# Graph attention loop: the window match moves from VectorE to ScalarE, the product goes behind the running sums, and VectorE's sum of features and gathered rows waits for a pause that ScalarE keeps after each landing

## The diff under test

In layer 1's loop ScalarE makes the match as relu(1 - abs(column - place)), with a table of negated places that VectorE writes once (it lies where layer 0's weights were). VectorE's step now runs forward scan, backward scan, addition to the window's sums, product, sum of features and rows. ScalarE waits for the gather's landing, makes two one-column copies, one after the other, and the second releases VectorE's sum. Eight unused rows of `idx_t` and their memset go, and the semaphores of the two layer norms are shared.

```diff
+        rel_minus = w_t
+        far = oh0[:, 0, :, :]
...
             def step(i, k, live):            # ScalarE
...
+                if live(2):
+                    g, b = group(i, k, 2), k % 2
+
+                    if live(3):
+                        act.wait_ge(oh_done, g)
+                    for j in range(LANES):
+                        nc.scalar.activation(far[:, j, :], iota_w[:, :], ACT.Abs,
+                                             bias=rel_minus[:, bass.ds(g, 1), j:j + 1].rearrange("p a j -> p (a j)")) \
+                          .then_inc(far_done, 1)
+                    act.wait_ge(far_done, (g + 1) * LANES)
+                    if live(4):
+                        act.wait_ge(sums_done, g - 1)
+                    nc.scalar.activation(oh[:, b, :, :], far, ACT.Relu, bias=one_col[:, 0:1], scale=-1.0) \
+                      .then_inc(oh_done, 1)
                 if live(2):
                     g, c = group(i, k, 2), (k - 2) % 4
...
                     nc.scalar.activation(head, head, ACT.Copy, scale=fac[:, c:c + 1]).then_inc(rescaled, 1)
+                if live(0):
+
+                    act.wait_ge(m_ready[k], (i + 1) * 16 * LANES)
+                    if live(1):
+                        act.wait_ge(landed, group(i, k))
+                    nc.scalar.copy(pause[:, 0:1], one_col[:, :]).then_inc(paused, 1)
+                    act.wait_ge(paused, group(i, k) + 1)
+                    nc.scalar.copy(pause[:, 1:2], pause[:, 0:1]).then_inc(landed, 1)
                 if live(2):
                     g, b = group(i, k, 2), k % 2
...
             def step(i, k, live):            # VectorE
...
-                    if live(4):
-                        dve.wait_ge(sums_done, g - 1)
-                    window_match(oh[:, b, :, :], i, k, 2, oh_done)
-
                     dve.wait_ge(scan_done, g + 1)
...
-                if live(3):
-                    b = (k - 3) % 2
-
-                    dve.wait_ge(exp_done, group(i, k, 3) + 1)
-                    nc.vector.tensor_tensor(ec[:, b, 1, :, :], m[:, (k - 3) % SLOTS, :, :],
-                                            ec[:, b, 0, :, :], ALU.mult).then_inc(mul_done, 1)
                 if live(4):
                     g, b = group(i, k, 4), k % 2
...
                                             .rearrange("p (q w) -> p q w", q=2), ALU.add).then_inc(added, 1)
+                if live(3):
+                    b = (k - 3) % 2
+
+                    dve.wait_ge(exp_done, group(i, k, 3) + 1)
+                    nc.vector.tensor_tensor(ec[:, b, 1, :, :], m[:, (k - 3) % SLOTS, :, :],
+                                            ec[:, b, 0, :, :], ALU.mult).then_inc(mul_done, 1)
                 if live(0):
 
-                    dve.wait_ge(m_ready[k], (i + 1) * 16 * LANES)
+                    dve.wait_ge(landed, group(i, k) + 1)
                     dve.wait_ge(ea_loaded[k], (i + 1) * 16)
```

More of the change, by code:

```diff
@@ L109, in gnn_kernel @@
         tiny_col = sb("tiny_col", [P, 1])
+        one_col = sb("one_col", [P, 1])
+        pause = sb("pause", [P, 2])
         warm = sb("warm", [P, 1])
@@ L124, in gnn_kernel @@
         hi_g = sb("hi_g", [G, GROUP], BF16)
-        idx_t = sb("idx_t", [P, G + SLOTS, LANES])
+        idx_t = sb("idx_t", [P, G, LANES])
         rel_t = sb("rel_t", [P, G, LANES])
@@ L210, in gnn_kernel @@
         window_cols = sem("window_cols")
-        spares_ready = sem("spares_ready")
         eps_ready = sem("eps_ready")
@@ L263, in gnn_kernel @@
         x1_done = sem("x1_done")
[L264 to L268, removed]
         h2_done = sem("h2_done")
@@ L284, in gnn_kernel @@
         fall_done = sem("fall_done")
+        rel_turned_over = sem("rel_turned_over")
+        far_done = sem("far_done")
+        paused = sem("paused")
+        landed = sem("landed")
         fac_done = sem("fac_done")
@@ L575, in _ @@
                            allow_small_or_imprecise_dtypes=True).then_inc(window_cols, 1)
-            nc.gpsimd.memset(idx_t[:, G:G + SLOTS, :], 0.0).then_inc(spares_ready, 1)
             def norm_last(c, ch, shift_sem, raw_sem, last_sem):
@@ L644, in _, with normalize @@
         def _(act):
-            def normalize(stat_sem, std_sem, shift_sem, done, left):
+            def normalize(turn, done, left):
                 def deviation(c):
                     a0, a1 = CHUNKS[c][0], CHUNKS[c][-1] + 1
-                    act.wait_ge(stat_sem, a1)
+                    act.wait_ge(aggr_done, turn * NBLK + a1)
                     nc.scalar.activation(std[:, a0:a1], meanvar[:, a0:a1, 1], ACT.Sqrt,
-                                         bias=eps_col[0:NP_, 0:1]).then_inc(std_sem, 1)
+                                         bias=eps_col[0:NP_, 0:1]).then_inc(std_done, 1)
                 deviation(0)
@@ L656, in normalize @@
                         deviation(c + 1)
-                    act.wait_ge(shift_sem, c + 1)
+                    act.wait_ge(shift_done, turn * NCH + c + 1)
                     for a in ch[:len(ch) - left]:
@@ L664, in _ @@
                    .then_inc(lists_loaded, 16)
-            act.wait_ge(eps_ready, 2)
+            act.wait_ge(eps_ready, 3)
             nc.scalar.activation(warm[:, :], eps_col[:, :], ACT.Sqrt)
@@ L673, in _ @@
                    .then_inc(lists_loaded, 16)
-            normalize(aggr_done, std_done, shift_done, h_done, 1)
+            normalize(0, h_done, 1)
             act.dma_start(w_sb[:, :], mlp_w).then_inc(w_loaded, 16)
@@ L699, in _ @@
             nc.scalar.activation(warm[:, :], eps_col[:, :], ACT.Sqrt)
-            normalize(aggr1_done, std1_done, shift1_done, h2_done, 0)
+            normalize(1, h2_done, 0)
             nc.scalar.activation(warm[:, :], eps_col[:, :], ACT.Exp)
@@ L770, in _ @@
             act.wait_ge(acc_zero, 1)
+            act.wait_ge(rel_turned_over, 1)
             act.wait_ge(base_ready, 1)
@@ L997, in _ @@
             nc.vector.memset(tiny_col[:, :], TINY).then_inc(eps_ready, 1)
+            nc.vector.memset(one_col[:, :], 1.0).then_inc(eps_ready, 1)
             nc.vector.memset(dst_g[LATE_ROWS:G, :], -1).then_inc(lists_set, 1)
@@ L1000, in _, with norm_stats, norm_scale @@
             nc.vector.memset(w_g[LATE_ROWS:G, :], 0.0).then_inc(lists_set, 1)
-            def norm_stats(c, ch, stats_sem, aggr_sem):
+            def norm_stats(turn, ch):
                 for a in ch:
-                    nc.vector.bn_stats(stats[:, a, :], xs[0:NP_, a, :]).then_inc(stats_sem, 1)
-                dve.wait_ge(stats_sem, ch[-1] + 1)
+                    nc.vector.bn_stats(stats[:, a, :], xs[0:NP_, a, :]).then_inc(stats_done, 1)
+                dve.wait_ge(stats_done, turn * NBLK + ch[-1] + 1)
                 for a in ch:
-                    nc.vector.bn_aggr(meanvar[:, a, :], stats[:, a, :]).then_inc(aggr_sem, 1)
-            def norm_scale(c, ch, std_sem, rstd_sem, shift_sem):
+                    nc.vector.bn_aggr(meanvar[:, a, :], stats[:, a, :]).then_inc(aggr_done, 1)
+            def norm_scale(turn, c, ch):
                 a0, a1 = ch[0], ch[-1] + 1
-                dve.wait_ge(std_sem, c + 1)
-                nc.vector.reciprocal(rstd[:, a0:a1], std[:, a0:a1]).then_inc(rstd_sem, 1)
-                dve.wait_ge(rstd_sem, c + 1)
+                dve.wait_ge(std_done, turn * NCH + c + 1)
+                nc.vector.reciprocal(rstd[:, a0:a1], std[:, a0:a1]).then_inc(rstd_done, 1)
+                dve.wait_ge(rstd_done, turn * NCH + c + 1)
                 nc.vector.scalar_tensor_tensor(out=shift[:, a0:a1], in0=meanvar[:, a0:a1, 0], scalar=-1.0,
                                                in1=rstd[:, a0:a1], op0=ALU.mult, op1=ALU.mult) \
-                  .then_inc(shift_sem, 1)
+                  .then_inc(shift_done, 1)
             def lists_to_float():
@@ L1035, in _ @@
                 dve.wait_ge(chunk_loaded[c], 16)
-                norm_stats(c, ch, stats_done, aggr_done)
+                norm_stats(0, ch)
                 if c >= 1:
-                    norm_scale(c - 1, CHUNKS[c - 1], std_done, rstd_done, shift_done)
+                    norm_scale(0, c - 1, CHUNKS[c - 1])
                 if c == 1:
                     lists_to_float()
-            norm_scale(NCH - 1, CHUNKS[-1], std_done, rstd_done, shift_done)
+            norm_scale(0, NCH - 1, CHUNKS[-1])
             def turned(bank):
@@ L1046, in _ @@
             dve.wait_ge(src_turned, 1)
-            nc.vector.tensor_copy(idx_t[:, 0:G, :], turned(ps_mt[:, 0, :])).then_inc(idx_ready, 1)
+            nc.vector.tensor_copy(idx_t[:, :, :], turned(ps_mt[:, 0, :])).then_inc(idx_ready, 1)
             dve.wait_ge(rel_turned, 1)
@@ L1055, in _ @@
             dve.wait_ge(idx_ready, 1)
-            nc.vector.tensor_scalar(to_spare[:, :, :], idx_t[:, 0:G, :], -1.0, spare[:, 0:1], ALU.mult, ALU.add) \
+            nc.vector.tensor_scalar(to_spare[:, :, :], idx_t[:, :, :], -1.0, spare[:, 0:1], ALU.mult, ALU.add) \
               .then_inc(spare_ready, 1)
@@ L1105, in _ @@
             dve.wait_ge(idx0_ready, G)
```

(10 more changed lines are left out.)

## What the kernel has to compute

```python
h = jnp.maximum(_layernorm(x), 0.0)
x = x + (h + 3 * segment_sum(edge_weight[:, None] * h[dst], src, n)) / 4      # layer 0
h = jnp.maximum(_layernorm(x), 0.0)
m = h[src] + edge_attr                                                          # layer 1
mx = segment_max(m, dst, n)
ex = exp(m - mx[dst])
a = ex / segment_sum(ex, dst, n)[dst]
agg = segment_sum(m * a, dst, n)
x = x + relu(agg @ mlp_w.T + mlp_b) * scale + h
```

## Where the time went without the edit

| what | value |
|---|---|
| time, median of three | 1489.92 us |
| profiled execution: its time, its span | 1485.18 us, 1483.3 us |
| busy PE / DVE / ACT / POOL | 985.0 / 771.9 / 367.7 / 1133.1 us |
| first and last sum of features and rows (L1224) | 863.5 and 1440.3 us |
| forward scan L1193, backward scan L1201, match L1066 | 1277, 1274, 420 ns each |
| product L1208, sum of features and rows L1224 | about 670, 694 ns each |
| ScalarE: copy L710, exponential L740 | 586, 597 ns each |
| ScalarE: drop L719, factor L724, rescale L733 | 295, 203, 298 ns each |
| indirect DMA of the gather L631 on POOL, x416 | 1073 ns each |
| VectorE's sum L1224 waited for the gather's DMA | 75.4 us in 90 waits |
| VectorE's match L1066 waited for TensorE's sums | 54.3 us in 86 waits (860 to 1400 us) |

### Its profile

The page is one execution under the profiler, slowest core; times in us unless marked ns, Lnnn a source line. Parts: engine busy times, 40 slices in busy tenths (PEclk is TensorE's granted clock), DMA queues, the critical chain, the costliest instruction groups (busy, mean ns, idle before and its releaser), DMA issues.

```text
span 1483.3 us, 20237 instructions
## 1 busy us (share of the span) xinstructions
PE 985.0 (66%) x5003; PEld 720.6 (49%) x5003; DVE 771.9 (52%) x2180; ACT 367.7 (25%) x816; POOL 1133.1 (76%) x873
## 2 busy tenths in 40 slices
PE   3766666666666666666620047888888888888876
PEld 2544444444444444444410036666666666666654
DVE  6633333333333333332342357777777777777774
ACT  3311111111111111111100323333333333334333
POOL 4888888888888888888887467777777777777741
PEclk9955555555555555555555569999999999998987
DMA  9444444444444444445454523333333333333311
GB/s 298 56 40 39 39 39 40 40 38 39 40 39 39 40 40 40 38 39 85 45 86 60 133 72 98 96 97 90 96 94 92 96 93 94 95 91 97 91 36 45
DMA packets 124675, 106.35 MB, mean 72 GB/s; under 512 B 18306, under 2 KB 103780, under 8 KB 124128
## 3 DMA queue, kind: packets, MB, share of 16 engines
q0 software_dynamic: 73216, 54.58, 28.0%
q1 hardware_dynamic: 50608, 50.68, 11.8%
q10 hardware_dynamic: 816, 0.70, 0.2%
HBM read 66.98 MB, written 38.91 MB: 71 GB/s over the span
## 4 chain that ended last, share of the span: by engine, by line
PE 28%; DMA 24%; POOL 22%; issue 11%; DVE 11%; DVEq 2%; ACT 2%; ACTq 0%; POOLq 0%; SPq 0%
DMA side_table<-msg,idx 23%; POOL side_table L605 19%; PE ps_sum L899 11%; DVE mx L1201 7%; PE ps_b L885 6%; PE ps_b L883 3%; PE ps_cap L875 3%; POOL msg L631 2%; DVEq L376 2%; PE ps_b L826 1%; PE ps_mt L846 1%; PE ps_cap L863 1%; DVE oh L1066 1%; ACT mix L693 1%; ACT hs L659 1%
## 5 line engine op out<-in xcount | busy, mean ns | idle before, releaser
L605 POOL DMA_INDIRECT side_table<-msg,idx x416 | 660.9, 1589 | 146.1 <-issue 93.7
L631 POOL DMA_INDIRECT msg<-h_table,idx_t x416 | 446.6, 1073 | 136.7 <-issue 126.2
L846 PE MATMUL ps_mt<-equal,ohw 128*64 128x128 f32 x832 | 192.3, 408 | 167.8 <-issue 145.6
L846 PEld LDWEIGHTS ps_mt<-equal,ohw 128*64 128x64 f32 x832 | 154.7, 214 | 253.1 <-issue 253.1
L826 PE MATMUL ps_b<-hwin,mix 64*128 64x128 f32 x832 | 204.1, 419 | 74.8 <-ACT mix L693 74.8
L1100 DVE TENSOR_TENSOR idx<-away,idx_t 128x4 int32<-128x4 f32 x104 | 17.0, 163 | 450.7 <-POOLq L604 450.0
L826 PEld LDWEIGHTS ps_b<-hwin,mix 64*128 64x128 f32 x832 | 175.2, 309 | 114.3 <-ACT mix L693 84.9
L899 PEld LDWEIGHTS ps_sum<-oh,ec 128*128 128x128 f32 x1664 | 207.3, 196 | 45.3 <-issue 43.1
L899 PE MATMUL ps_sum<-oh,ec 128*128 128x64 f32 x1664 | 200.6, 275 | 0.0
L693 ACT COPY mix<-ps_mt 64x512 f32<-64x512 f32 x104 | 60.2, 579 | 375.2 <-PE ps_mt L846 375.2
L1201 DVE TENSOR_TENSOR_SCAN mx<-ps_cap,mx 128x511 f32<-128x511 f32 x104 | 132.5, 1274 | 0.0
(11 more groups left out here) (122 smaller groups left out, 946.6 us busy)
## 6 DMA issues: line engine op xcount, KB each, us to landing
m<-in_edge_attr_dram SPq DMA_DIRECT2D x103, 256.0 KB, 2.8
side_table<-m SPq DMA_DIRECT2D x4, 1664.0 KB, 8.2
side_table<-msg,idx POOLq DMA_INDIRECT x416, 3.3
msg<-h_table,idx_t POOLq DMA_INDIRECT x416
hwin<-h_table SPq DMA_DIRECT2D x104, 32.0 KB, 2.1
side_in<-side_table SPq DMA_DIRECT2D x12, 256.0 KB, 4.4
h_table<-hs SPq DMA_DIRECT2D x12, 224.0 KB
xs<-in_x_dram SPq DMA_DIRECT2D x6, 256.0 KB, 6.9
```

The costliest lines, as they stand in the source:

```text
L605: nc.gpsimd.indirect_dma_start(side_tables[t][:, :], bass.IndirectOffsetOnAxis(ap=idx0[:, k, j:j + 1], axis=0), msg[:, k, j, :], None, com ...
L631: nc.gpsimd.indirect_dma_start(gathered[:, g % LANDING, j, :], None, h2_table[:, :], bass.IndirectOffsetOnAxis(ap=rows[:, g, j:j + 1], axi ...
L846: mm = pe.matmul(ps_mt[0:WINDOW, b, j * P:(j + 1) * P], ohw[:, b, j, :], equal[:, b, j, :], start=True, stop=True)
```

## On the chip

The edit cost 4.5% of the run time.

The changed kernel takes 1555.89 us (median of four, 1552.76 to 1559.75) beside 1488.80 us: a ratio of 1.0454, 95% interval 1.0418 to 1.0491. It is slower by 67 us; 1500 had been forecast, 1460 to 1522. The profiled executions span 1557.9 and 1483.3 us; they lie 75 us apart where the medians lie 67 apart.

What follows compares the result with a forecast made beforehand. The prediction took a ring over two groups through ScalarE's match and pause to bound the loop: 5.6 to 5.85 us a group where 5.57 stood, so 0.1 us more a group, about 10 us in all: 1500 us, between 1460 and 1522.

Steps and rivals of the forecast that it cites:

- the old ring: Loop before the change: backward scan, TensorE's sums, VectorE's match, without slack, 5.57 us a group; moving the match removes it.
- the new ring: Loop after the change, through TensorE, ScalarE's match and pause, VectorE's sum and scans: 11.2 to 11.7 us for two groups.
- the term for TensorE: In the loop's ring over two groups, backward scan to the end of TensorE's transposes: 4.46 us.
- the way to a faster kernel: In the loop, ScalarE's activations overlap, ring under 5.4 us, GpSimd sets 5.3 us a group, about 1462 us; faster: chance 0.38.

## Review

### Why the kernel became 67 us slower, and where the prediction failed

**The main cause.** The change put five activations (1.6 us) on ScalarE ahead of the pause that releases VectorE's next sum. That closed a ring of waits over two groups: backward scan, TensorE up to its transposes, ScalarE's copy, match, drop, factor, rescale and pause, VectorE's sum and two scans. At full clock a turn takes 11.4 us, 5.7 a group, and it leaves TensorE idle for 1.71 us in every second group. In 27 of 41 such turns of two groups TensorE's granted clock then fell from 1.00 to 0.50 (from 2.4 to 1.2 GHz) for some 3 us, and the turn took about 13 us. The mean of the looped groups was 6.31 us where the kernel before had 5.56. Three runs show it. With the match moved to the end of ScalarE's step, same work and same pause, the kernel took 1451.13 us, and without the pause 1444.73: either opens the ring. With three more filler matmuls (matmuls whose product nobody reads) per group, which leave the ring as it is but keep the clock at 1.00, it took 1509.49, a ratio to the kernel before of 1.0202 where the change had 1.0454, and the looped groups took 5.73 us each. Between the profiled executions, 75 us apart, the half clock is about 46 us (79 intervals of 0.58), the ring at full clock 14, the last 15 intervals 11 and the first eight 5. Most of the loss is thus the half clock, which came only where the ring left TensorE idle.

**Right: the old ring and its end.** The prediction read that the loop before was bound by scan, TensorE's sums and VectorE's match, 5.57 us, and that moving the match opens this ring. With the match on ScalarE and the pause left out the group fell to 5.30 us and the kernel to 1444.73; with the match put back on VectorE, and the pause kept, the old ring came back at 5.60.

**Right: the new ring.** It was summed at 11.2 to 11.7 us for two groups, with 1.6 to 1.9 for the match. The trace shows 11.4 where the clock held, the match 1.6 us from first to last activation (1123.91 to 1125.51), from the end of the transposes to VectorE's sum 3.73 us, sum and scans 3.20. At full clock the looped groups took 0.17 us more than before (5.73 and 5.56), where the forecast had put 0.1.

**Wrong: the term for TensorE.** The prediction took "backward scan to the end of the transposes 4.46 us" unchanged from the kernel before. It measured 6.12 us in a turn with the fallen clock, and 4.46 again where fillers held the clock at 1.00. The prediction asked how long the ring is and not how long TensorE idles in it, and put the cost of a falling clock at nothing. The profile before had a hint of the clock's part: behind group 87 there is no filler, the granted clock falls there, and the last 15 intervals took 5.98 us each in place of 5.56 (they also carry part of the closing MLP). "0.1 us more a group, about 10 us in all" became 0.75 us in the looped groups and 75 us over all intervals. The Trainium skill, TensorE: Matmul & The Clock Gate, "HAM oscillation — how this bites in real kernels", describes a loop in which TensorE's waits let the clock fall again and again so that each burst starts at 1.2 GHz. The waits in that loop are waits for a DMA of about 3 to 5 us, and every burst starts slow. This case's trace agrees in the pattern, 1.00, then 0.50 for some 3 us, then 1.00, but here no wait in the loop was longer than 1.84 us, and the clock fell in 27 of 41 turns; with the filler the clock was 1.00 throughout the loop.

**Wrong: the last groups.** They were not priced apart. The last 15 intervals took 6.71 us where they had taken 5.98, some 11 us more. They have no filler in either kernel, but that alone is not the loss: without the pause they took 5.38 us, with the pause and the match on VectorE 6.51, with the pause and the match last 5.86. So the pause is part of it, but not the pause alone, as with the match last no loss is left; why these groups took longer in detail stays open.

**Not what happened: the way to a faster kernel.** That was to come from ScalarE's activations overlapping so well that the ring closes under 5.4 us. They did overlap (1.06 us for four), yet the ring stayed at 5.7. But its second half, GpSimd at 5.3 us a group and about 1462 us, is what happened once the ring was open: 5.20 and 5.30 us, 1451 and 1445 us, on a chip where the kernel before took 1481.51.

**GpSimd was no part of the loss, and may explain the gain with the ring open.** Its DMAs took 1003 ns on the mean against 1073 before, and its waits for VectorE appeared because VectorE was late. The traces show when VectorE disturbs it. A DMA that begins while VectorE's product, sum of features and rows or match is running ends about 0.82 us after that instruction does (it takes 0.95 us at the least and up to 1.48); a DMA already begun when one of them starts keeps its 0.95 us. In the kernel before 206 of the 416 DMAs of the gather began under one of them and took 1.20 us on the mean, in the changed kernel 75. With the match last in ScalarE's step it was 76, and without the pause 120: an estimate from these counts, and from what each DMA took above 0.95 us, is 34 and 22 us less in all than before, where the time from the first to the last sum got 32 and 30 us shorter (the two kernels ran beside a kernel before that took 1481.51 us, 7 us less than beside the changed kernel). No run changed these moments alone. The Trainium skill, GPSIMD Engine Reference, "Specifications", says that GpSimd shares SBUF interfaces with VectorE, with contention when a VectorE instruction has two inputs in SBUF. The product is such an instruction, and this case's trace agrees: 1.39 us for a DMA that began 0.10 us into the product, in the kernel before, against 0.95 us.

### What to carry to other kernels

A wait that is put on an in-order engine ties the waiter to everything ahead of it in that engine's step. Before moving work there, walk the ring it closes, and place the work behind the release and not ahead of it: here that order alone moved the kernel from 4.5% slower to 1.9% faster.

When a ring grows by a few per cent, look at what it leaves idle on TensorE. When its waits grow it may run its next burst at half clock, which here cost about three times what the longer ring did (46 and 14 us).

### What the runs showed that had not been expected

- Idle stretches of about 1.7 us came before the falls of the clock to 0.50 in the changed kernel, in the turn shown with one of 0.81 us a little earlier; waits of 1.03 us in every looped group in the kernel before, and of 1.07 us in every second with more filler, left it at 1.00. The same pattern didn't always bring a fall: 14 of 41 pairs of the changed kernel kept the full clock, and with the match last in ScalarE's step six waits of 1.6 to 1.7 us brought two falls. What decides between them stays open.
- The two groups of a turn aren't alike: intervals of 5.14 and 6.26 us alternate even at full clock. TensorE finds the backward scan done in one of the two steps and waits 1.71 us for it in the other.
- GpSimd's gather can run at 1.26 us a DMA, 5.04 us a group, beside VectorE; the kernel before had 5.56 in the loop. What counts is whether a DMA begins before or after VectorE's instruction: 0.15 us before VectorE's product it took 0.95 us, 0.17 us after the product's start 1.34. Whether the place of product and sum alone sets the pace wasn't tried.
